# Layer 0 cross attention: one transfer instead of seven for the row of maxima, and the row scores of the next sequence begun half a step later

## The chip, the cores and the metric

The kernel runs on one core of a Trainium2 chip. The metric is the device time of one execution in microseconds (us), lower is better. The chip's engines are named as in the profile: PE (TensorE, with PEld for its weight loads), DVE (VectorE), ACT (ScalarE), POOL (GpSimd) and SP (SyncE, which here issues all transfers; SPq is its DMA queue).

## The reference

A decoder of two layers over x of 32 sequences x 56 tokens x 256 channels: a state-space block, a cross attention over a context of 32 x 1500 x 64, an FFN, then a self attention, a second cross attention and a mixture of experts, with a layer norm behind each. The change is in the first cross attention alone, which is, cut to its core:

```python
q_big = apply_rope(einsum('bshk,hkq->bshq', hidden_q @ Wq.T, w_kc_q))
kv_r  = apply_rope(kv_c)                       # 1500 rows of 64
scores = einsum('bhsr,bhlr->bhsl', einsum('bshq,hqr->bhsr', q_big, W_qr),
                                   einsum('bld,hdr->bhlr', kv_r, W_kr))
attn  = softmax(scores, axis=-1)               # 16 heads x 56 queries over 1500 keys
ctx_c = einsum('bhsl,bld->bhsd', attn, kv_r)
return (einsum('bhsd,hkd->bhsk', ctx_c, w_kc_kv) ...) @ Wo.T
```

## The kernel before

Weights of queries and keys are folded ahead of the stage, so that a query of a head is 64 numbers and the scores of one sequence are one product of 896 columns (16 heads x 56 queries) against 1500 keys, cut in 12 chunks of 125 keys. A loop goes over the 32 sequences; in iteration b the attention of sequence b runs beside the preparation of sequence b + 1.

**Attention of b.** Six steps u = 0 to 5, each of two key chunks. PE's `key_scores` (L1599, L1601) makes the scores of one chunk in two halves g of 448 columns, each of two matmuls into one of three PSUM banks. The second matmul takes in row MROW = 96 of `b_q`, which holds minus the maximum of each query, so that ACT's `exps` (L1053) has only to take the exponential into `b_pt`. A half may be begun when the exponential of three halves before has been taken (`b_exp`). PE's `values(u - 1)` (L1617) multiplies the keys with the exponentials of the step before, and `b_ones` with sums of pairs of them that POOL's `pair_sum` (L1318) makes gives the denominators (L1626). `context_out` on ACT (two copies, L929) empties both accumulators in step 1 of the next sequence; `values(0)` waits for it (`b_oev`). DVE's `reciprocals` (L714), SP's `spread` (8 transfers, L435) and DVE's `outputs` (L720) normalise.

**Preparation of b + 1.** In step 0 PE's `key_transposes` (L1570) turn the keys. ACT's `keys_out` (r = 0 and 1, three copies each) and `keys_doubled` write `b_khi`, DVE's `keys_rest` (L700) the rest `b_klo`. ACT has them in its order between the exponentials: exps(0), keys_out(0), exps(1), keys_out(1), keys_doubled, exps(2), context_out, exps(3). Then come the maxima: for each of 7 groups of 128 queries three products with 500 keys, the 21 "row scores" (L1585, in three PSUM banks in turn), each reduced by DVE (`maxima`, L706). `row_scores(k)` waits until DVE has reduced k - 3, and the first ones until `keys_rest` is done. `ROW_SLOTS` says where PE makes them: for each step three places, one between and behind the halves of its first chunk, one in the same places of its second chunk, one behind its values. The 7 x 3 maxima are reduced to 7 (L709), PE transposes them behind step 4 (`maxima_rows`, L1591) to 7 partitions x 128, ACT negates them into `b_mrow` (`rows_out`, L1044), and SP copies `b_mrow` into row 96 of `b_q` (`maxima_to_row`, L427) with seven transfers of 512 bytes, one for each partition. PE's step 0 of sequence b + 1 begins with a wait for all seven (`b_rld`).

SP's order in an iteration: keys_next (the load of a context, which waits for POOL's copy `keep_values`, L1308), maxima_to_row, spread. DVE's: keys_rest, outputs, maxima, reciprocals. Semaphores count up; each engine works its own list in order.

Of the kernel before, what the change touches and what calls it, by code (L numbers as in the profile page):

```python
# [12 lines left out]
F32 = mybir.dt.float32  # L13
# [5 lines left out]
NSEQ, S, D = 32, 56, 256  # L19
# [15 lines left out]
MROW = 96  # L35
NQ = H * S
QUART = NQ // 4
QT = NQ // 128
ROWS = 3 * QT
ROW_SLOTS = (((), (), ()), ((), (0, 1), (2, 3, 4)), ((5, 6), (7, 8), (9, 10, 11)), ((12, 13), (14, 15), (16, 17, 18)),  # L40
             ((19, 20), (), ()), ((), (), ()))
INTER = 704
FB = 6
HD = D // H
# [40 lines left out]
def build(nc, a, out, stages=6):  # L85
# [3 lines left out]
    def sb(name, shape, dt=F32):  # L89
        size = int(np.prod(shape[1:])) * (2 if dt == BF16 else 4)  # L90
        size = (size + 63) // 64 * 64
        h = nc.alloc_sbuf_tensor_at(name, shape, dt, offset=cursor[0])
        cursor[0] += size
        return h

    def sig(name, credit=0):
        s = Signal(nc, name, credit)
        if credit:
            rings.append(s)
        return s  # L100
# [79 lines left out]
    b_q = sb("b_q", [128, 2, NQ], F32R)  # L180
# [18 lines left out]
    b_mrow = sb("b_mrow", [QT, 128], F32R)  # L199
# [119 lines left out]
    b_rcp, b_spr, b_nrm, b_rld = sig("b_rcp"), sig("b_spr"), sig("b_nrm"), sig("b_rld")  # L319
# [45 lines left out]
    def _(sp):  # L365
# [23 lines left out]
        with sp.Fori(0, NS // 2) as i:  # L389
            for j in range(2):  # L390
                n = 2 * i + j
# [31 lines left out]
        def maxima_to_row(nb, nj):  # L423

            sp.wait_ge(b_row.sem, b_row.at(nb + 1))
            for i in range(QT):
                sp.dma_start(b_q[MROW:MROW + 1, nj, 128 * i:128 * i + 128].bitcast(F32), b_mrow[i:i + 1, :].bitcast(F32)).then_inc(b_rld.sem, 16)  # L427

        def spread(b):

# [7 lines left out]
        load_kv(0, 0)  # L438
        load_kv(1, 1)
        maxima_to_row(0, 0)  # L440
        keys_next(0, 0)
        maxima_to_row(1, 1)
        with sp.Fori(0, NSEQ // 2 - 2) as i:
            for j in range(2):
                b = 2 * i + j + 1
                keys_next(b, 1 - j)
                maxima_to_row(b + 1, j)
                spread(b - 1)
# [91 lines left out]
    def _(dve):  # L540
# [83 lines left out]
        with dve.Fori(0, NS // 2) as i:  # L624
            for j in range(2):
                n = 2 * i + j
# [67 lines left out]
        def keys_rest(b, j):  # L694
            for r in range(2):
                dve.wait_ge(b_ktev.sem, b_ktev.at(3 * b + r + 1))
                for par in range(2):
                    lo, hi = (t[64 * rows:64 * rows + 64, j, 6 * KP * r:6 * KP * r + 6 * KP].rearrange(
                        "p (m two k) -> p two m k", two=2, k=KP)[:, par, :, :] for t, rows in ((b_klo, 0), (b_khi, par)))
                    v.tensor_tensor(lo, ps[64 * par:64 * par + 64, r, 0:3 * KP].rearrange("p (m k) -> p m k", k=KP),  # L700
                                    hi.bitcast(F32), ALU.subtract).then_inc(b_klev.sem, 1)

        def maxima(b, j):
            for k in range(ROWS):
                dve.wait_ge(b_rmm.sem, b_rmm.at((ROWS + 3) * b + 2 + k + 1))
                v.tensor_reduce(b_mx3[:, j, k // 3, k % 3:k % 3 + 1], ps[:, k % 3, 0:4 * KP], AX.X, ALU.max  # L706
                                ).then_inc(b_mxd.sem, 1)
            dve.wait_ge(b_mxd.sem, b_mxd.at(ROWS * (b + 1)))
            v.tensor_reduce(b_mx[:, j, :], b_mx3[:, j, :, :], AX.X, ALU.max).then_inc(b_mxc.sem, 1)  # L709

        def reciprocals(b):

            dve.wait_ge(b_dev.sem, b_dev.at(b + 1))
            v.reciprocal(b_rec[:], b_ds[:]).then_inc(b_rcp.sem, 1)  # L714

        def outputs(b):

            dve.wait_ge(b_spr.sem, b_spr.at(128 * (b + 1)))
            mine = q_ctx[:, :, bass.ds(S * b, S)]
            v.tensor_tensor(mine, mine, b_rrep[:].rearrange("p (i s) -> p i s", s=S), ALU.mult).then_inc(b_nrm.sem, 1)  # L720
# [9 lines left out]
        with dve.Fori(0, NSEQ // 2 - 2) as i:  # L730
            for j in range(2):
                b = 2 * i + j + 2
                keys_rest(b + 1, 1 - j)
                outputs(b - 2)
                maxima(b + 1, 1 - j)
                reciprocals(b - 1)
        keys_rest(NSEQ - 1, 1)
        outputs(NSEQ - 4)
        maxima(NSEQ - 1, 1)
        for b in range(NSEQ - 3, NSEQ):  # L740
            reciprocals(b)
            outputs(b)
# [10 lines left out]
        with dve.Fori(0, NCH) as c:  # L753
# [8 lines left out]
            for s in range(TPC):  # L762
                t, j = TPC * c + s, s % 2
# [164 lines left out]
    def _(act):  # L928
# [44 lines left out]
        with act.Fori(0, NS // 2) as i:  # L973
            for j in range(2):
                n = 2 * i + j
# [5 lines left out]
        with act.Fori(0, NCH) as c:  # L981
            for s in range(TPC):
                t, j = TPC * c + s, s % 2
# [56 lines left out]
        def rows_out(nb, nj):  # L1040
            act.wait_ge(b_rmm.sem, b_rmm.at((ROWS + 3) * (nb + 1)))
            if not (isinstance(nb, int) and nb == 0):
                act.wait_ge(b_rld.sem, b_rld.at(16 * QT * nb))
            nc.scalar.activation(b_mrow[:], ps[0:QT, 2, 0:128], ACT.Copy, scale=-1.0).then_inc(b_row.sem, 1)  # L1044

        def exps(b, c):
# [388 lines left out]
    def _(pe):  # L1435
# [128 lines left out]
        def key_transposes(nb, nj):  # L1564
            pe.wait_ge(b_kvt.sem, b_kvt.at(nb + 1))
            take_waits()
            for r in range(2):
                for q in range(3):
                    c = 6 * r + 2 * q
                    ins = nc.tensor.transpose(ps[:, r, KP * q:KP * q + KP],  # L1570
                                              b_kv[:, nj, c:c + 2, :].rearrange("p c d -> p (c d)"), ident[0:KP, 0:KP])
                ins.then_inc(b_rmm.sem, 1)
# [15 lines left out]
        def maxima_rows(nb, nj):  # L1588

            pe.wait_ge(b_mxc.sem, b_mxc.at(nb + 1))  # L1590
            nc.tensor.transpose(ps[0:QT, 2, 0:128], b_mx[:, nj, :], ident[:]).then_inc(b_rmm.sem, 1)  # L1591

        def key_scores(b, j, c, rows=None):
            for g in range(2):
                pe.wait_ge(b_exp.sem, b_exp.at(2 * KC * b + 2 * c + g - 2))


                bank = ps[0:KP, 3 + (2 * c + g) % 3, 0:CHUNK]
                mm(bank, b_khi[:, j, KP * c:KP * c + KP],  # L1599
                   q_all[:, :, bass.ds(S * b, S)].rearrange("p (i g) s -> p g i s", g=2)[:, g, :, :], start=True, stop=False)  # L1600
                mm(bank, b_klo[:, j, KP * c:KP * c + KP],  # L1601
                   b_q[:, j, CHUNK * g:CHUNK * g + CHUNK], start=False, stop=True).then_inc(b_st.sem, 1)
                if rows:
                    row_scores(rows[0], rows[1], rows[2][g:g + 1])

        def values(b, u):

            n = STEPS * b + u
            pe.wait_ge(b_exp.sem, b_exp.at(4 * n + 4))
            if u == 0:  # L1610
                pe.wait_ge(b_kvc.sem, b_kvc.at(b + 1))
                if not (isinstance(b, int) and b == 0):
                    pe.wait_ge(b_oev.sem, b_oev.at(b))
                take_waits()
            for c in (2 * u, 2 * u + 1):
                for g in range(2):
                    ins = mm(ps[64 * g:64 * g + 64, 6, 0:CHUNK], b_kvr[:, c, :],  # L1617
                             b_pt[:, c % 4, CHUNK * g:CHUNK * g + CHUNK],
                             start=c == 0, stop=c == KC - 1, skip_group_check=True)
            ins.then_inc(b_pv.sem, 1)  # L1620
            pe.wait_ge(b_two.sem, b_two.at(n + 1))
            if u == 0 and not (isinstance(b, int) and b == 0):
                pe.wait_ge(b_dev.sem, b_dev.at(b))
                take_waits()
            for q in range(4):
                ins = mm(ps[32 * q:32 * q + 32, 7, 0:QUART], b_ones[:], b_sum[:, QUART * q:QUART * q + QUART],  # L1626
                         start=u == 0, stop=u == STEPS - 1, skip_group_check=True)
            ins.then_inc(b_den.sem, 1)

        def sequence(b, j, nb, first=False):  # L1630


            for u in range(STEPS):
                one, two, three = ROW_SLOTS[u] if nb is not None else ((), (), ())
                if u == 0:
                    pe.wait_ge(b_rld.sem, b_rld.at(16 * QT * (b + 1)))
                key_scores(b, j, 2 * u, (nb, 1 - j, one))
                if u == 0 and nb is not None:
                    key_transposes(nb, 1 - j)
                key_scores(b, j, 2 * u + 1, (nb, 1 - j, two))  # L1640
                if u:
                    values(b, u - 1)
                elif not first:
                    values(b - 1, STEPS - 1)
                row_scores(nb, 1 - j, three)
                if u == 4 and nb is not None:
                    maxima_rows(nb, 1 - j)
# [361 lines left out]
```

## Time and profile before

| | |
|---|---|
| Time, median of 3 runs | 2906.03 us (2903.24 to 2910.85) |
| The profiled execution: its own time | 2904.97 us |
| Its span, first to last instruction | 2903.2 us |
| Busy: PE / DVE / ACT / POOL | 2522.6 / 1654.2 / 1229.9 / 1442.8 us |
| Mean granted TensorE clock | 0.919 |
| First matmul of sequence 0 / of sequence 31 of the stage | 563.56 / 1613.38 us |

Span and starts are on the trace's own clock, from its first instruction; the time is 1.8 us more than the span. The granted clock is a share of 2.4 GHz; 0.50 is the level of 1.2 GHz. In a timeline row stand start and length of the group, engine, line, operation, what it writes and reads, the count, and in brackets the idle time of the engine ahead of it and what ended that. The first start of a group of matmuls is that of its first matmul; a matmul is pipelined, so the next starts ahead of its end.

### The profile page before, as it was taken

Reading aid. Unit: us, or ns where it says so; the run is one execution under the profiler, and the core shown is the slowest. Engines: PE = TensorE matmul, PEld = TensorE weight load, DVE = VectorE, ACT = ScalarE, POOL = GpSimd, SP = SyncE. Lnnn points to the kernel's source line nnn. Section 1 sums busy time; section 2 is a strip of 40 time slices with the busy share of each in tenths; the row PEclk is TensorE's granted clock in tenths of the full one; section 3 lists DMA queues with packets and bytes.
Section 4 is the critical chain, followed back from the end, with each engine's and each line's share of the span. In section 5 each row is a group of like instructions: output and inputs, shape, how many; then the busy total and the mean of one; then the engine's idle time right before and its main releaser. Section 6 shows DMA issues by size and latency. Waiting matters only on the chain. (4 is left out here: it accounts for less than half of the span.)

```text
span 2903.2 us, 53113 instructions
## 1 busy us (share of the span) xinstructions
PE 2522.6 (87%) x16744; PEld 1670.7 (58%) x16744; DVE 1654.2 (57%) x2550; ACT 1229.9 (42%) x2370; POOL 1442.8 (50%) x1198
## 2 busy tenths in 40 slices
PE   4256999699999999998999999899888759999997
PEld 1123666355555555554555565577666558888886
DVE  3998777555545555544555232466645466666665
ACT  3112222344445444444544211244334436676654
POOL 0452555466665666666566300244435336565664
PEclk8567999799999999999999999899979779999999
DMA  2352110000000000000000200000000035555554
GB/s 70 85 147 56 30 32 19 27 15 17 17 18 19 22 17 17 17 17 19 18 22 12 76 1 0 2 1 0 0 1 0 9 89 165 151 168 153 168 159 134
DMA packets 108105, 144.65 MB, mean 50 GB/s; under 512 B 26053, under 2 KB 82741, under 8 KB 108054
## 3 DMA queue, kind: packets, MB, share of 16 engines
q1 hardware_dynamic: 108054, 143.97, 17.7%
q8 instruction: 32, 0.52, 0.1%
q14 instruction: 19, 0.16, 0.0%
HBM read 134.14 MB, written 2.31 MB: 47 GB/s over the span
## 5 line engine op out<-in xcount | busy, mean ns | idle before, releaser
L1053 ACT ACTIVATE b_pt<-ps 125x448 f32<-125x448 f32 x768 | 393.2, 547 | 489.1 <-PE ps L1601 469.6
L1318 POOL TENSOR_TENSOR b_sum<-b_pt 125x448 f32<-125x448 f32 x384 | 439.6, 1165 | 213.5 <-PE ps L1626 192.0
L706 DVE TENSOR_REDUCE b_mx<-ps 128x1 f32<-128x500 f32 x672 | 405.1, 669 | 158.3 <-PE ps L1585 157.5
L1599 PE MATMUL ps<-q_all,b_khi 128*125 (+1 forms) x768 | 312.0, 406 | 72.7 <-DMA b_q<-b_mrow 72.5
L1617 PE MATMUL ps<-b_pt,b_kvr 125*64 125x448 f32 x1536 | 336.3, 559 | 3.8 <-issue 2.9
L1601 PE MATMUL ps<-b_q,b_klo 128*125 128x448 f32 x768 | 292.4, 381 | 0.0
L1417 POOL TENSOR_TENSOR e_gulo<-e_wgu,e_guhi 128x512 fp32r<-128x512 f32 x136 | 191.9, 1411 | 172.3 <-ACT e_guhi L929 170.9
L700 DVE TENSOR_TENSOR b_klo<-ps,b_khi 64x375 fp32r<-64x375 f32 x128 | 69.9, 546 | 358.2 <-ACT b_khi L929 356.2
L1585 PE MATMUL ps<-b_khi,b_q 96*128 96x500 f32 x672 | 256.6, 432 | 9.0 <-DVE b_klo L700 9.0
L1599 PEld LDWEIGHTS ps<-q_all,b_khi 128*125 128x125 f32 x768 | 151.0, 197 | 118.3 <-issue 89.9
L1876 PE MATMUL ps<-e_xhi,e_guhi 128*128 (+1 forms) x544 | 201.4, 370 | 10.4 <-issue 10.4
L1876 PE MATMUL ps<-e_xhi,e_gulo 128*128 (+1 forms) x544 | 200.9, 369 | 0.0
L1876 PE MATMUL ps<-e_xlo,e_guhi 128*128 (+1 forms) x544 | 200.7, 369 | 0.0
L1375 POOL TENSOR_TENSOR n_km<-n_kf,n_hm 128x448 f32<-128x448 f32 x128 | 115.7, 934 | 166.4 <-ACT n_kf L929 166.4
L1617 PEld LDWEIGHTS ps<-b_pt,b_kvr 125*64 125x64 f32 x1536 | 97.6, 139 | 160.4 <-issue 128.6
L905 DVE TENSOR_TENSOR e_hlo<-e_h,e_hhi 128x448 fp32r<-128x448 f32 x136 | 127.9, 941 | 87.7 <-ACT e_hhi L929 87.7
L1585 PEld LDWEIGHTS ps<-b_khi,b_q 96*128 96x128 f32 x672 | 120.7, 191 | 92.7 <-issue 39.6
L1484 PE MATMUL ps<-m_h,ident 96*96 96x448 f32 x128 | 83.0, 820 | 102.8 <-DVE m_h L634 102.7
L1422 POOL TENSOR_TENSOR e_dlo<-e_wd,e_dhi 128x256 fp32r<-128x256 f32 x136 | 145.1, 1067 | 52.7 <-ACT e_dhi L929 52.7
L1601 PEld LDWEIGHTS ps<-b_q,b_klo 128*125 128x125 f32 x768 | 152.3, 198 | 19.4
L676 DVE TENSOR_TENSOR a_prod<-ps,a_rope 96x448 f32<-96x448 f32 x256 | 141.7, 613 | 32.7 <-PE ps L1532 31.8
L1265 POOL TENSOR_TENSOR m_dbu<-m_du,m_bb 96x1792 f32<-96x1792 f32 x16 | 84.9, 5306 | 149.7 <-DVE m_du L623 90.6
(240 smaller groups left out, 4963.6 us busy)
## 6 DMA issues: line engine op xcount, KB each, us to landing
e_wgu<-in_W_exp SPq DMA_DIRECT2D x136, 256.0 KB, 2.8
e_tw<-route_rows SPq DMA_DIRECT2D x136, 224.0 KB, 3.3
e_wd<-in_W_exp SPq DMA_DIRECT2D x136, 128.0 KB, 2.5
b_kv<-in_ctx SPq DMA_DIRECT2D x32, 375.0 KB
m_bb<-bc_rows SPq DMA_DIRECT2D x16, 672.0 KB, 6.6
m_cc<-bc_rows SPq DMA_DIRECT2D x16, 672.0 KB, 4.6
b_rrep<-b_rec SPq DMA_DIRECT2D x256, 28.0 KB, 1.8
b_q<-b_mrow SPq DMA_DIRECT2D x224, 0.5 KB, 1.6
```

Source lines behind the costliest of these rows:

```text
L676: ins = v.tensor_tensor(a_prod[:, q, k, :].rearrange("p (b s) -> p b s", s=S), ps[0:HALFQ, 2 * q + half, 0:CHUNK].rearrange("p (b s) -> p ...
L706: v.tensor_reduce(b_mx3[:, j, k // 3, k % 3:k % 3 + 1], ps[:, k % 3, 0:4 * KP], AX.X, ALU.max).then_inc(b_mxd.sem, 1)
L905: v.tensor_tensor(e_hlo[:, j, :], e_h[:, j, :], e_hhi[:, j, :].bitcast(F32), ALU.subtract).then_inc(e_hl.sem, 1)
L1053: nc.scalar.activation(b_pt[:, c % 4, CHUNK * g:CHUNK * g + CHUNK], ps[0:KP, 3 + (2 * c + g) % 3, 0:CHUNK], ACT.Exp).then_inc(b_exp.sem, 1)
L1318: ins = p.tensor_tensor(b_sum[:, half], b_pt[:, 2 * u % 4, half], b_pt[:, 2 * u % 4 + 1, half], ALU.add)
L1417: p.tensor_tensor(e_gulo[:, j, :], e_wgu[:, j, :], e_guhi[:, j, :].bitcast(F32), ALU.subtract).then_inc(e_gul.sem, 1)
L1422: p.tensor_tensor(e_dlo[:, j, :], e_wd[:, j, :], e_dhi[:, j, :].bitcast(F32), ALU.subtract).then_inc(e_dl.sem, 1)
L1585: mm(ps[:, r, 0:4 * KP], b_q[0:MROW, nj, 128 * i:128 * i + 128], b_khi[0:MROW, nj, 4 * KP * r:4 * KP * r + 4 * KP], start=True, stop=True) ...
L1599: mm(bank, b_khi[:, j, KP * c:KP * c + KP], q_all[:, :, bass.ds(S * b, S)].rearrange("p (i g) s -> p g i s", g=2)[:, g, :, :], start=True, ...
L1601: mm(bank, b_klo[:, j, KP * c:KP * c + KP], b_q[:, j, CHUNK * g:CHUNK * g + CHUNK], start=False, stop=True).then_inc(b_st.sem, 1)
L1617: ins = mm(ps[64 * g:64 * g + 64, 6, 0:CHUNK], b_kvr[:, c, :], b_pt[:, c % 4, CHUNK * g:CHUNK * g + CHUNK], start=c == 0, stop=c == KC - 1 ...
L1876: ins = mm(ps[:, 2 * w + j, 0:CHUNK], m, x, start=n == 0, stop=n == len(parts) - 1)
```

## The change

The seven transfers become one, from 7 partitions of 128 elements to one partition of 896, and the semaphore counts follow. The row scores begin behind the values of step 1 instead of in its second chunk: step 1 has 3 of them instead of 5, and step 4 has 4 instead of 2. DVE does `outputs` behind `maxima` instead of ahead of it.

```diff
-ROW_SLOTS = (((), (), ()), ((), (0, 1), (2, 3, 4)), ((5, 6), (7, 8), (9, 10, 11)), ((12, 13), (14, 15), (16, 17, 18)),
-             ((19, 20), (), ()), ((), (), ()))
+ROW_SLOTS = (((), (), ()), ((), (), (0, 1, 2)), ((3, 4), (5, 6), (7, 8, 9)), ((10, 11), (12, 13), (14, 15, 16)),
+             ((17, 18), (19, 20), ()), ((), (), ()))
...
             sp.wait_ge(b_row.sem, b_row.at(nb + 1))
-            for i in range(QT):
-                sp.dma_start(b_q[MROW:MROW + 1, nj, 128 * i:128 * i + 128].bitcast(F32), b_mrow[i:i + 1, :].bitcast(F32)).then_inc(b_rld.sem, 16)
+            sp.dma_start(b_q[MROW:MROW + 1, nj, :].rearrange("p (i n) -> p i n", n=128).bitcast(F32),
+                         b_mrow[:].bitcast(F32)).then_inc(b_rld.sem, 16)
...
                 keys_rest(b + 1, 1 - j)
+                maxima(b + 1, 1 - j)
                 outputs(b - 2)
-                maxima(b + 1, 1 - j)
                 reciprocals(b - 1)
         keys_rest(NSEQ - 1, 1)
+        maxima(NSEQ - 1, 1)
         outputs(NSEQ - 4)
-        maxima(NSEQ - 1, 1)
...
-                act.wait_ge(b_rld.sem, b_rld.at(16 * QT * nb))
+                act.wait_ge(b_rld.sem, b_rld.at(16 * nb))
...
-                    pe.wait_ge(b_rld.sem, b_rld.at(16 * QT * (b + 1)))
+                    pe.wait_ge(b_rld.sem, b_rld.at(16 * (b + 1)))
```

## Rows read from the trace of the kernel before

**Rows 1.** Waits from 563 to 1640 us: total, times, longest.

```profile
PE ps L1599 <- DMA b_q<-b_mrow: 72.5, 32, 5.9
PE ps L1585 <- DVE b_klo L700: 5.3, 8, 1.9
```

**Rows 2.** Windows: length, busy time and count of PE, PEld, DVE, ACT, POOL; granted clock, DMA.

```profile
597.47:1613.38 1015.91, 944.43 (x5160) 522.88 (x5160) 526.05 (x839) 500.38 (x1020) 621.57 (x537) 0.96 0.06 18
937.52:971.42 33.90, 31.74 (x173) 17.37 (x173) 17.22 (x28) 16.50 (x34) 20.94 (x19) 0.95 0.06 18
768.48:801.83 33.35, 30.45 (x172) 16.49 (x173) 17.75 (x28) 16.52 (x34) 20.72 (x19) 1.00 0.06 19
1478.49:1511.71 33.22, 30.45 (x172) 16.47 (x173) 17.80 (x28) 16.51 (x34) 20.55 (x19) 1.00 0.06 18
```

**Rows 3.** Timeline around the start of the sequence at 937.52.

```profile
931.86 4.31 SPq L427 DMA_DIRECT2D b_q<-b_mrow  x7
934.74 0.59 PE L1626 MATMUL ps<-b_sum,b_ones 125*32 125x224 f32 x8
937.52 0.47 PE L1599 MATMUL ps<-q_all,b_khi 128*125 x1 [2.19 <-DMA b_q<-b_mrow]
939.62 0.57 PE L1601 MATMUL ps<-b_q,b_klo 128*125 128x448 f32 x1
```

**Rows 4.** Timeline, steps 0 and 1 of the sequence that begins at 971.42.

```profile
972.18 0.98 ACT L1053 ACTIVATE b_pt<-ps 125x448 f32<-125x448 f32 x2 [4.49 <-PE ps L1601]
975.54 0.59 PE L1626 MATMUL ps<-b_sum,b_ones 125*32 125x224 f32 x8
976.88 0.84 ACT L929 ACTIVATE b_khi<-b_khi 64x750 fp32r<-64x750 f32 x1
977.74 0.98 ACT L1053 ACTIVATE b_pt<-ps 125x448 f32<-125x448 f32 x2
978.06 0.49 PE L1585 MATMUL ps<-b_khi,b_q 96*128 96x500 f32 x1 [0.52 <-DVE b_klo L700]
978.61 0.55 ACT L929 ACTIVATE q_ctx<-ps 128x448 f32 x1
979.41 1.72 PE L1617 MATMUL ps<-b_pt,b_kvr 125*64 125x448 f32 x8 [0.18 <-issue]
```

**Rows 5.** Timeline, steps 3 and 4 of the same sequence.

```profile
987.89 4.19 DVE L706 TENSOR_REDUCE b_mx<-ps 128x1 f32<-128x500 f32 x7 [1.59 <-PE ps L1585]
...
989.60 0.37 PE L1599 MATMUL ps<-q_all,b_khi 128*125 x1
...
990.23 0.37 PE L1599 MATMUL ps<-q_all,b_khi 128*125 x1
...
995.37 0.37 PE L1599 MATMUL ps<-q_all,b_khi 128*125 x1
...
995.77 0.37 PE L1599 MATMUL ps<-q_all,b_khi 128*125 x1
...
998.45 0.28 PE L1591 MATMUL ps<-ident,b_mx 128*7 128x128 f32 x1
...
998.70 2.25 POOL L1318 TENSOR_TENSOR b_sum<-b_pt 125x448 f32<-125x448 f32 x2 [1.27 <-PE ps L1626]
```

**Rows 6.** DMA issues: tile, count, KB each, median us from issue to landing.

```profile
b_rrep<-b_rec SPq DMA_DIRECT2D x256, 28.0 KB, 1.8
b_q<-b_mrow SPq DMA_DIRECT2D x224, 0.5 KB, 1.6
```

**Rows 7.** Line L720 (`outputs`): durations in ns, min/median/max.

```profile
L720 DVE TENSOR_TENSOR q_ctx<-q_ctx,b_rrep x32: 624/1148/1587, 639.0 to 1651.7; 128x448 f32 x28, 128x448 f32<-128x448 f32 x4
```

**Rows 8.** Timeline, start of sequence 0 and step 0 of sequence 31.

```profile
558.06 4.40 SPq L427 DMA_DIRECT2D b_q<-b_mrow  x7
...
563.56 0.74 PE L1599 MATMUL ps<-q_all,b_khi 128*125 128x448 f32 x1 [5.88 <-DMA b_q<-b_mrow]
...
1618.60 0.59 PE L1626 MATMUL ps<-b_sum,b_ones 125*32 125x224 f32 x8
```

## The prediction

> **What bounds the kernel now.** I read the page for the share of each engine, the waits of the cross attention, the timeline over three sequences, and windows of one sequence each, for their length and clock. PE sets the stage's pace: between the starts of sequence 1 and sequence 31 PE is busy 944 of 1016 us [rows 2]. Its one large wait is the one the change is aimed at: 72.5 us in 32 waits for the transfers of the row of maxima, 5.9 ahead of sequence 0 and (72.5 - 5.9) / 31 = 2.15 ahead of each other one [rows 1]. The timeline shows why: the seven transfers are issued over 4.31 us from 931.86, the last at about 935.6, and it lands 1.6 later [rows 3, 6]. PE has ended step 5 by about 935.3 and begins again at 937.52 [rows 3].
>
> The windows show a second loss. Most sequences have a mean granted clock of 0.95, and their second half of step 0 runs at 1.2 GHz (one matmul takes 0.57 us at 939.62, against 0.37 at full clock) [rows 2, 3, 5]. The clock falls behind 24 of these 31 waits. In the other seven it stays at 1.00, from the one at 768.48 to the one at 1478.49 [rows 2]. At 0.95 about 0.05 x 33.9 = 1.7 us of full-clock work is lost, yet a sequence at 1.00 is only 33.90 - 33.3 = 0.6 us shorter, where 33.3 is the mean of 33.35 and 33.22 [rows 2]. Something else takes back 1.1 us, and the seven undisturbed sequences show what: ACT's chain. From the sequence's start at 971.42 ACT works without a pause from its first exponential (972.18) over the keys to `keys_doubled` (976.88, 0.84), exps(2) at 977.74 and the copy of the context at 978.61 to 979.16. PE, at the end of step 0 about 976.1, waits 0.52 us for `b_klo`, which hangs on the same copies, and begins values(0) at 979.41, 0.25 behind ACT's copy [rows 4]. So values(0) comes 7.99 us behind the sequence's start however fast PE is.
>
> **The change, part by part.**
>
> *The transfer.* ACT's copy ends where SP issues at 931.86; one issue takes 4.31 / 7 = 0.62 us and a 0.5 KB transfer lands 1.6 us after its issue, one of 28 KB 1.8 [rows 3, 6]. The merged one has 3.5 KB, between the two, so 1.6 to 1.8 below any extra; I take 1.7, and it lands at 933.6, before PE gets there (935.3) with 1.7 us to spare. The whole wait goes: -2.15 per sequence. If this cover were gone, each us of landing beyond it would be a us per sequence. The Trainium skill (DMA: Bandwidth & Descriptors, Rules for kernel authors) puts it that transfers under 64 KB pay mostly overhead and are to be merged, and gives about 2 us as a transfer's fixed cost; by that it lands at 933.9, and the sum is the same.
>
> *What is late next.* The clock has no 2.15 us wait to fall behind, so I take every sequence as one of the seven at 1.00: 33.3, not the mean (1613.38 - 597.47) / 30 = 33.86 [rows 2]. ACT's chain starts 0.76 behind PE's start as before (ACT is free 3 us earlier: it idled 4.49 ahead of its first exponential), so values(0) stays at 7.99 [rows 4]. PE now has no row scores to make in that time, and waits instead: it may begin the last half of chunk 3 only when the first exponential of exps(2) is taken (977.74 + 0.5), so about 1.0 us there and 0.5 ahead of values(0). These are new waits in the records, but no new time.
>
> *The row scores.* Step 1 has two fewer, step 4 two more. In step 1 they stood in time that PE waits for ACT: no gain. In step 4 they lie on PE's path. Two halves with a row score between start 990.23 - 989.60 = 0.63 apart, without one 995.77 - 995.37 = 0.40 [rows 5]: 0.23 each, +0.46 per sequence. The bounds are 0 (other waits of step 4 take them in) and 0.46 + 0.29 for one more wait on DVE's reduction; I take 0.46. The maxima are ready later: seven reductions in a row take 4.19 us from 987.89, in step 3; the same pattern one step later (995.37 - 989.60 = 5.77) ends at 997.85, with L709 at 998.1, and PE comes to the transpose at 998.45 + 0.46 = 998.9 [rows 5]. Covered by 0.8 us; with that gone, each 0.6 us reduction would cost its length.
>
> *DVE's order.* `outputs` (0.62 alone, up to 1.59) [rows 7] goes behind the maxima and pushes the reciprocal and the 8 spread transfers back by as much; but they now stand behind one row transfer instead of seven, which gives 3.7 us. The next load of a context waits for POOL's copy, 5 us into the next sequence. Nothing on the path: 0. `outputs` now runs beside POOL's `pair_sum`, 998.70 to 1000.95 [rows 5], needed some 1.3 us later. The Trainium skill (SBUF — State Buffer, on the shared port pair) says that a DVE operation with two SBUF inputs and a GpSimd operation that reads SBUF shut each other out. The spread 624 to 1587 ns of L720 agrees; by it `pair_sum` is 0.6 us later, still hidden, and without it the sum is the same.
>
> *The sum.* A sequence: 33.3 - 2.15 + 0.46 = 31.6, so 30 x (33.86 - 31.6) = 67.8 (with 33.86 - 31.6 = 2.26). Start of sequence 0: issued at 558.06, awaited until 563.56; six issues of 4.40 / 7 go, 3.8 [rows 8]. Sequence 0 itself: 2.15 - 0.46 = 1.7. Sequence 31 has no keys to prepare, so the clock there costs in full: its denominators start at 1618.60, 5.22 behind 1613.38; undisturbed, and with transposes that sequence 31 lacks, it is 975.54 - 971.42 = 4.12. At least 1.1 is lost there, and I take the 1.7 of above [rows 4, 8]. Together 75.0 us. The profiled execution took 2904.97, so 2830; the median of the runs is 1.1 above it, so **2831 us**, 2.6% less. The end of the stage (last reciprocal, 8 transfers, projection) is untouched.
>
> **Rivals.**
>
> *A. The clock falls behind the new wait.* PE idles about 1.5 us of the 2 us ahead of values(0). For it: in most sequences the clock fell behind 2.15 us of idling. Against: behind the 0.52 + 0.18 us of the seven it did not fall [rows 4]. A low stretch then lies in steps 1 and 2, where PE is the bound, and costs the 1.7 us of above in full, as it does in sequence 31. In every sequence it would be 31 x 1.7 = 53: 2884. In a third of them, 2849.
>
> *B. Slower: the merged transfer moves its seven pieces one after another.* Its destination is a single partition, which none of the 0.5 KB transfers of before had with more than one piece. The place is PE's wait at a sequence's start. At 1.6 us for each piece it lands 11.2 us after its issue at 931.86 + 0.46, at 943.5, against 937.5 now: +6.0 per sequence, some 190 us, so 3090. It decides from a landing of 5.2 us on (937.5 less 932.3); below 3 us nothing is lost. Against: a 28 KB transfer over many partitions lands in 1.8 [rows 6]. The Trainium skill (DMA: Bandwidth & Descriptors, on the semaphore and the number of engines) says that the engines used are the largest number up to 16 that divides the outermost dimensions of both sides. Here both are 7, so seven engines and no such row of pieces.
>
> *C. It doesn't shorten the sequence.* Something else is ready only when the seven transfers have landed, as POOL's last `pair_sum` or its cast of the queries. The timeline has none: both are needed 4 us into the sequence or later. The time is then within a few us of 2906.
>
> **How the numbers follow.** The forecast, with the clock at 1.00 in nearly all sequences: 0.76, range 2817 (row scores of step 4 free, 31 x 0.46 less) to 2843 (an extra 0.29 per sequence and the 3 us by which the runs differ). A, in any larger share: 0.18. B 0.03. C 0.03. What tells a change from none for this kernel is about 0.3%, 9 us. Faster: 0.94, same 0.03, slower 0.03. The range takes in A up to some six in ten sequences: 2816 to 2866.
>
> **What would show it.** In the profile after: no wait of L1599 for b_mrow except ahead of sequence 0, some 1.7 us; sequences of 31.6 us; values(0) 8.0 us behind the sequence's start, with new PE idle ahead of L1601 or L1599 and L1617 released by ACT; L1585's waits for b_klo gone; the granted clock of the stage near 1.00. Clock at 0.95 per sequence with the low stretch behind values(0) says A; a landing of several us says B. I would be wrong if ACT's chain did not stay at 7.99 us: were values(0) free to come at PE's own pace, about 1.3 us more per sequence would be gained, some 40 us; I see nothing that shortens the chain.

## The result, and the profile after

The changed kernel takes 2834.84 us (median of 4 runs, 2830.32 to 2837.99), the kernel before 2907.62 in the same session: a ratio of 0.975, interval 0.973 to 0.977. The forecast was 2831, which is 2.6% less where 2.5% was measured.

PE's waits in the loop of the stage, in the kernel after (total, times, longest), are other ones than in [rows 1]:

```profile
PEld ps L1599 <- ACT b_pt L1053: 40.9, 60, 1.2
PE ps L1599 <- ACT b_pt L1053: 23.4, 30, 0.8
PE ps L1617 <- ACT q_ctx L929: 12.5, 30, 0.5
```

The wait for the row of maxima is gone in this stretch (590 to 1530 us). It has been replaced by two waits for ACT in each sequence, 23.4 / 30 = 0.78 and 12.5 / 30 = 0.42 us long by the rows of PE; the row of PEld is the weight load ahead of the first of the two matmuls. The prediction had about 1.0 and 0.5. The windows of the loop and of one sequence, with the columns of [rows 2]:

```profile
594.83:1541.44 946.61, 910.72 (x5164) 494.99 (x5161) 509.61 (x839) 499.07 (x1020) 615.06 (x536) 1.00 0.06 19
910.37:941.88 31.51, 30.36 (x177) 16.50 (x173) 17.01 (x28) 16.63 (x34) 20.67 (x18) 1.00 0.07 19
```

Thirty sequences take 946.61 us, 31.55 each, where they took 1015.91, and the granted clock is 1.00 instead of 0.96. It does not fall once in these thirty. The timeline of the sequence that begins at 910.37 shows the row's transfer and the chain of ACT, as [rows 3] and [rows 4] did:

```profile
906.96 0.77 SPq L426 DMA_DIRECT2D b_q<-b_mrow  x1
909.86 0.59 PE L1626 MATMUL ps<-b_sum,b_ones 125*32 125x224 f32 x8
910.37 0.47 PE L1599 MATMUL ps<-q_all,b_khi 128*125 x1
...
914.49 0.59 PE L1626 MATMUL ps<-b_sum,b_ones 125*32 125x224 f32 x8
915.77 0.83 ACT L929 ACTIVATE b_khi<-b_khi 64x750 fp32r<-64x750 f32 x1
916.63 0.98 ACT L1053 ACTIVATE b_pt<-ps 125x448 f32<-125x448 f32 x2
917.23 0.47 PE L1599 MATMUL ps<-q_all,b_khi 128*125 x1 [0.75 <-ACT b_pt L1053]
917.50 0.55 ACT L929 ACTIVATE q_ctx<-ps 128x448 f32 x1
918.30 1.72 PE L1617 MATMUL ps<-b_pt,b_kvr 125*64 125x448 f32 x8 [0.40 <-ACT q_ctx L929]
```

PE goes from the denominators into the next sequence in 0.51 us (909.86 to 910.37), against 2.78 in [rows 3]. Then values(0) starts 918.30 - 910.37 = 7.93 us behind the sequence's start, as it did before in the sequences in which the clock did not fall (7.99 in the one of [rows 4]), though PE had nothing of its own to do for more than 1 us of them.

The start of the stage and of its last sequence, as in [rows 8]:

```profile
560.69 0.90 SPq L426 DMA_DIRECT2D b_q<-b_mrow  x1
562.72 0.73 PE L1599 MATMUL ps<-q_all,b_khi 128*125 128x448 f32 x1 [2.42 <-DMA b_q<-b_mrow]
...
1541.44 0.46 PE L1599 MATMUL ps<-q_all,b_khi 128*125 128x448 f32 x1
...
1545.07 0.58 PE L1626 MATMUL ps<-b_sum,b_ones 125*32 125x224 f32 x8
```

### The profile page after: what moved, and what is told of

It is laid out like the page before. It is cut to its first block and busy times, and to the rows that moved or that the text cites. A ratio compares the mean times of both kernels' runs of the same rounds, so it can differ in the third digit from the quotient of the medians.

```text
span 2834.5 us, 52921 instructions
## 1 busy us (share of the span) xinstructions
PE 2496.5 (88%) x16744; PEld 1647.1 (58%) x16744; DVE 1638.8 (58%) x2550; ACT 1228.7 (43%) x2370; POOL 1437.9 (51%) x1198
## 5 line engine op out<-in xcount | busy, mean ns | idle before, releaser
L1318 POOL TENSOR_TENSOR b_sum<-b_pt 125x448 f32<-125x448 f32 x384 | 432.8, 1147 | 241.7 <-PE ps L1626 223.8
L1599 PE MATMUL ps<-q_all,b_khi 128*125 (+1 forms) x768 | 300.5, 391 | 28.0 <-ACT b_pt L1053 25.5
L1601 PE MATMUL ps<-b_q,b_klo 128*125 128x448 f32 x768 | 281.1, 366 | 0.0
L1876 PE MATMUL ps<-e_xhi,e_guhi 128*128 (+1 forms) x544 | 202.0, 371 | 10.4 <-issue 10.4
L1599 PEld LDWEIGHTS ps<-q_all,b_khi 128*125 128x125 f32 x768 | 143.3, 187 | 80.7 <-ACT b_pt L1053 45.7
L676 DVE TENSOR_TENSOR a_prod<-ps,a_rope 96x448 f32<-96x448 f32 x256 | 141.7, 613 | 32.9 <-PE ps L1532 31.9
L1601 PEld LDWEIGHTS ps<-b_q,b_klo 128*125 128x125 f32 x768 | 144.1, 188 | 19.0
```

The costliest lines, as they stand in the source:

```text
L676: ins = v.tensor_tensor(a_prod[:, q, k, :].rearrange("p (b s) -> p b s", s=S), ps[0:HALFQ, 2 * q + half, 0:CHUNK].rearrange("p (b s) -> p ...
L1318: ins = p.tensor_tensor(b_sum[:, half], b_pt[:, 2 * u % 4, half], b_pt[:, 2 * u % 4 + 1, half], ALU.add)
L1599: mm(bank, b_khi[:, j, KP * c:KP * c + KP], q_all[:, :, bass.ds(S * b, S)].rearrange("p (i g) s -> p g i s", g=2)[:, g, :, :], start=True, ...
L1601: mm(bank, b_klo[:, j, KP * c:KP * c + KP], b_q[:, j, CHUNK * g:CHUNK * g + CHUNK], start=False, stop=True).then_inc(b_st.sem, 1)
L1876: ins = mm(ps[:, 2 * w + j, 0:CHUNK], m, x, start=n == 0, stop=n == len(parts) - 1)
```

## The experiments

Each has 5 runs, E2 has 9 and E7 has 12, beside 14 to 17 runs of the kernel before. Differences below are between medians, the ratio is to the kernel before. Its own median was 2907.6 beside the changed kernel and E5 to E7, and 2905.1 beside E1 to E4, so 2.5 us of a difference across the two groups can be theirs. "Sequence us" is read from the profiled execution.

| kernel | median us | ratio (interval) | sequence us |
|---|---|---|---|
| changed kernel | 2834.8 | 0.975 (0.973 to 0.977) | 31.55 |
| E1 transfer alone | 2817.3 | 0.970 (0.968 to 0.972) | 31.08 |
| E2 row scores and order alone | 2913.2 | 1.003 (1.002 to 1.004) | 33.7 or 34.7 |
| E3 keys_doubled later | 2808.8 | 0.966 (0.965 to 0.968) | 30.7 |
| E4 DVE's old order | 2835.3 | 0.976 (0.974 to 0.977) | 31.55 |
| E5 and the context's copy earlier | 2790.7 | 0.960 (0.958 to 0.962) | 30.2 |
| E6 four transfers | 2849.4 | 0.979 (0.977 to 0.981) | 31.9 |
| E7 E3 with seven transfers | 2917.4 | 1.003 (1.001 to 1.004) | 32.9 or 34.4 |

### E1. The merged transfer alone

The edit is the part of the change's diff on `maxima_to_row` and the counts of `b_rld`; `ROW_SLOTS` and DVE's order are those of before.

> The merged transfer alone; row scores and DVE's order as in the kernel before. Theory (PE's wait goes, ACT's chain holds values(0) at 8.0 us behind the sequence's start, and row scores 0 and 1 stand in time that PE waits for ACT anyway): a sequence of 33.3 - 2.15 = 31.1 us, 0.4 shorter than the changed kernel's 31.5, so about 12 us below it, near 2822; the granted clock stays at 1.00; PE waits some 0.5 us for b_klo ahead of row score 0 in every sequence. Rival (the moved row scores are what makes the gain possible, since the wait for b_klo takes the place of the one removed): slower than the changed kernel, by up to 0.5 us per sequence, near 2850.

It took 2817.3, 17.5 less than the changed kernel; 30 x 0.47 = 14 of it are in the sequences (31.08 against 31.55). The timeline of one of its sequences, which begins at 903.76:

```profile
903.76 0.47 PE L1599 MATMUL ps<-q_all,b_khi 128*125 x1
...
910.35 0.49 PE L1585 MATMUL ps<-b_khi,b_q 96*128 96x500 f32 x1 [0.48 <-DVE b_klo L700]
910.90 0.55 ACT L929 ACTIVATE q_ctx<-ps 128x448 f32 x1
911.14 0.40 PE L1585 MATMUL ps<-b_khi,b_q 96*128 96x500 f32 x1
911.71 0.60 PE L1617 MATMUL ps<-b_pt,b_kvr 125*64 125x448 f32 x2 [0.17 <-issue]
```

PE makes two row scores here and waits 0.48 us for `b_klo`, and still values(0) starts 7.95 behind the sequence's start. The two row scores are free in this place, and the wait for `b_klo` is too: values(0) starts 0.26 behind the end of ACT's copy (910.90 + 0.55 = 911.45), as it does in the changed kernel (0.25), where PE has no row score there. The rival falls: the moved row scores are no part of the gain, they cost 0.47 us in each sequence. (E1 differs in DVE's order too, which E4 shows to be worth nothing.)

### E2. The moved row scores and DVE's order alone

The edit is the rest of the diff, with seven transfers.

> The moved row scores and DVE's new order alone, with the seven transfers of the kernel before. Theory: PE's wait of 2.15 us and the fall of the clock behind it stay. Where the clock falls, values(0) of before came at 8.6 us because of PE, so that two row scores less there give back the 0.46 they cost in step 4; where it doesn't fall, they cost 0.46. Together 0 to 14 us slower than before, most likely 3, near 2910. Rival (the moved row scores gain by themselves): 2890 or less.

It took 2913.2, by the ratio 0.3% or 9 us more than before: inside the 0 to 14 expected, 3 above the likeliest. Two neighbouring sequences, with the columns of [rows 2]:

```profile
631.43:666.16 34.73, 32.00 (x172) 17.88 (x173) 17.02 (x28) 16.85 (x34) 20.59 (x19) 0.95 0.07 19
666.16:699.83 33.67, 30.38 (x172) 16.47 (x173) 17.02 (x28) 16.62 (x34) 20.63 (x19) 1.00 0.06 18
```

A sequence at full clock takes 33.67, 0.4 more than the 33.3 of [rows 2], as expected. One with a fall takes 34.7, not 33.9: I had thought that the fall's cost and the moved row scores would cancel, and they add. That the whole is only 9 us slower is because the clock fell behind 12 of 31 waits, not behind 24. So the expected 3 to 14 us were met by luck: one term was wrong, and the number of falls made up for it.

The term was wrong because a fall doesn't always lie where it lies in [rows 3]. There the clock is still full at the sequence's first L1601 and low at the third; in other sequences of the kernel before it is low from the first on. One of each, and one of E2:

```profile
937.82 0.36 PE L1601 MATMUL ps<-b_q,b_klo 128*125 128x448 f32 x1
734.80 0.57 PE L1601 MATMUL ps<-b_q,b_klo 128*125 128x448 f32 x1
734.27:768.48 34.21, 31.91 (x172) 17.81 (x173) 17.25 (x28) 16.73 (x34) 20.94 (x19) 0.95 0.06 18
```

```profile
631.96 0.57 PE L1601 MATMUL ps<-b_q,b_klo 128*125 128x448 f32 x1
```

The early fall costs 34.21 - 33.3 = 0.9 us in the kernel before where the later one costs 0.6, as PE is then late with the scores that ACT's chain begins with: values(0) comes 8.88 behind the start. All twelve falls of E2 are early ones. Its sequence of 34.7 is the 34.2 of before and 0.46 for the row scores.

### E3. keys_doubled behind context_out

```diff
             for u in range(STEPS):
                 if u == 5 and nb is not None:
                     rows_out(nb, nj)
-                if u == 1 and nb is not None:
-                    keys_doubled(nb, nj)
                 exps(b, 2 * u)
...
                     context_out(b - 1)
+                if u == 1 and nb is not None:
+                    keys_doubled(nb, nj)
                 exps(b, 2 * u + 1)
```

> The changed kernel with ACT's keys_doubled (0.83 us) moved from ahead of exps(2) to behind context_out, ahead of exps(3). Theory (ACT's chain sets when values(0) begins): values(0) comes 0.83 us earlier, at 7.1 us, a sequence takes 30.7 us instead of 31.5, and the time falls by 30 x 0.83 = 25 us to about 2810. Rival (PE's own pace or POOL's copy of the keys holds values(0)): no change against 2835.

It took 2808.8, 26 less than the changed kernel where 25 was expected. In the sequence that begins at 900.16:

```profile
900.16 0.47 PE L1599 MATMUL ps<-q_all,b_khi 128*125 x1
...
905.56 0.98 ACT L1053 ACTIVATE b_pt<-ps 125x448 f32<-125x448 f32 x2
...
906.42 0.55 ACT L929 ACTIVATE q_ctx<-ps 128x448 f32 x1
...
907.23 1.72 PE L1617 MATMUL ps<-b_pt,b_kvr 125*64 125x448 f32 x8 [0.40 <-ACT q_ctx L929]
907.25 0.83 ACT L929 ACTIVATE b_khi<-b_khi 64x750 fp32r<-64x750 f32 x1
```

values(0) starts at 7.07, 0.86 earlier. Taking 0.83 us off ACT's chain takes as much off the sequence: the chain is the bound of this part, shown by its removal and not by the waits alone. By the order of the waits this placing pays only with the moved row scores: those that PE makes ahead of values(0) in the old slots wait for the keys that this copy writes, and would now wait behind it, which is behind the start of values(0) (907.25 against 907.23). That is argued, and was not run.

### E4. DVE's old order

The edit puts `outputs` ahead of `maxima` again in the changed kernel, in the loop and behind it.

> The changed kernel with outputs ahead of maxima on DVE, as before. Theory (DVE's order lies on no path): the same as the changed kernel, within 3 us of 2835. Rival (outputs ahead of the maxima holds back the reductions, or its neighbour pair_sum): slower by up to 0.6 us per sequence, 2853.

It took 2835.3, the same. Line L720 in the changed kernel, and in this one (durations in ns, min/median/max):

```profile
L720 DVE TENSOR_TENSOR q_ctx<-q_ctx,b_rrep x32: 616/624/1506, 653.0 to 1578.2; 128x448 f32 x28, 128x448 f32<-128x448 f32 x4
```

```profile
L720 DVE TENSOR_TENSOR q_ctx<-q_ctx,b_rrep x32: 626/1268/1505, 632.6 to 1577.7; 128x448 f32 x28, 128x448 f32<-128x448 f32 x4
```

The order halves the operation's median and gains nothing.

### E5. The context's copy between the halves of exps(2)

In addition to E3, ACT empties the context's accumulator (q_ctx) behind the first half of exps(2), and that of the sums where it was:

```diff
-                exps(b, 2 * u)
+                exps(b, 2 * u, (lambda: values_out(b - 1)) if u == 1 and not (isinstance(b, int) and b == 0) else None)
...
-                    context_out(b - 1)
+                    sums_out(b - 1)
```

> The run with keys_doubled moved (2809), and ACT's copy of the context between the two halves of exps(2) instead of behind both; the copy of the sums stays behind them. Theory (ACT's chain still sets values(0), by the copy that PE awaits 0.40 us for): values(0) 0.4 us earlier, at 6.7 us; but POOL's pair_sum of step 1 now ends only 0.7 us ahead of the denominators that need it and hangs on the load of the context, so 0.3 to 0.4 us per sequence, 9 to 12 us less, near 2798. Rival (PE's own pace is reached, or POOL takes over at once): no change against 2809.

It took 2790.7, 18 less than E3, more than the 9 to 12 expected. Its profile has 30.24 us per sequence, 0.45 less, which is 14 us. The rest is within what runs of one kernel differ by. POOL's `pair_sum`, which was to take up to 0.1 us of the gain back, holds up nothing: PE does not wait for it in any of the thirty sequences. PE is now busy without a gap, as the profile counts it, in this window of 906 us:

```profile
594.00:1500.00 906.00, 905.93 (x5153) 493.96 (x5152) 509.82 (x839) 500.52 (x1018) 613.03 (x536) 1.00 0.07 20
```

So PE's own pace is all but reached. This is the fastest of the kernels.

### E6. Four transfers instead of one

```diff
-            sp.dma_start(b_q[MROW:MROW + 1, nj, :].rearrange("p (i n) -> p i n", n=128).bitcast(F32),
-                         b_mrow[:].bitcast(F32)).then_inc(b_rld.sem, 16)
+            for i, k in ((0, 2), (2, 2), (4, 2), (6, 1)):
+                sp.dma_start(b_q[MROW:MROW + 1, nj, 128 * i:128 * (i + k)].rearrange("p (i n) -> p i n", n=128).bitcast(F32),
+                             b_mrow[i:i + k, :].bitcast(F32)).then_inc(b_rld.sem, 16)
```

> The changed kernel with the row in four transfers (2, 2, 2 and 1 partitions) instead of one. Theory (the transfers are hidden while the last lands before PE has ended step 5, 3.4 us behind the first issue): the fourth is issued 1.9 to 2.3 us behind the first and lands 1.6 to 2.0 later, so PE waits 0.1 to 0.9 us per sequence, too short for the clock to fall: 3 to 28 us slower than 2835, most likely 15, near 2850. Rival (each transfer removed gains its share, whatever the cover): three of the six removed issues come back, half of 72 us, 2871.

It took 2849.4, 14.5 more than the changed kernel where 15 was expected. One sequence's start:

```profile
914.24 2.45 SPq L427 DMA_DIRECT2D b_q<-b_mrow  x4
...
918.03 0.46 PE L1600 MATMUL ps<-q_all,b_khi 128*125 x1 [0.31 <-DMA b_q<-b_mrow]
```

PE waits 0.31 us here and 0.28 on average in the thirty sequences, which take 0.35 more, and the clock does not fall in any of them. That is 10.4 of the 14.5 us. In the profiled executions the rest is in sequence 0: it starts 2.1 later (564.82 against 562.72) and takes 2.0 more, most of it since the clock falls in it once, behind a wait for ACT and not for the transfers:

```profile
572.83 0.47 PE L1600 MATMUL ps<-q_all,b_khi 128*125 128x448 f32 x1 [1.70 <-ACT b_pt L1054]
...
573.44 2.95 PE L1618 MATMUL ps<-b_pt,b_kvr 125*64 125x448 f32 x8
```

The eight products take 2.95 us where they take 1.72 at full clock. In the changed kernel the same wait is 2.11 us long, and the clock stays full behind it. So the rival falls (2849 and not 2871), and the mechanism is the expected one, but that the number came out to the microsecond is luck. Going from seven to four gives four fifths of the gain (58 of 73 us), for it is not each transfer that costs but what of the last one's landing stands out behind PE's step 5. Three would end an issue, 0.6 us, sooner and would be hidden by this measure; that was not run.

### E7. Seven transfers with keys_doubled later

The edit is E3 with the seven transfers of before, so E2 with ACT's chain 0.83 us shorter.

> Seven transfers as before, with the moved row scores, DVE's new order and keys_doubled later: the run of row scores and order (2913) with ACT's chain 0.83 us shorter. Theory (PE's wait stays, and where the clock falls behind it, ACT's chain had hidden part of what that costs): sequences at full clock gain 0.83, those with a fall less, together 12 to 25 us below 2913, near 2893. Rival (ACT's chain counts only where the transfers don't): no change against 2913.

It took 2917.4, no faster than E2's 2913.2: not the 12 to 25 us less that I expected. Two neighbouring sequences show why it isn't the rival either:

```profile
875.40:908.23 32.83, 30.25 (x172) 16.49 (x173) 17.02 (x28) 16.74 (x34) 20.56 (x19) 1.00 0.06 19
908.23:942.65 34.42, 31.83 (x173) 17.59 (x173) 17.02 (x28) 16.96 (x34) 20.69 (x19) 0.95 0.06 18
```

At full clock a sequence takes 32.83, 0.84 less than E2's 33.67, just what the chain gave up. With a fall it takes 34.42, 0.3 less than E2's 34.73. So a fall costs 1.6 us here and 1.0 in E2: with a shorter chain of ACT less of the clock's cost is hidden. (The moved row scores have no part in it, as an early fall costs 0.9 in the kernel before.) And the clock fell behind 27 of the waits instead of 12. The shorter chain and the dearer, more frequent falls cancel.

The counts are those of one execution each, and differ between executions too: the profiled one of E2 is the fastest of its nine (2909.15, mean clock 0.926, the others down to 0.922), that of E7 the slowest of its twelve (2923.3, 0.913, the others up to 0.919). The clocks of the two kernels don't overlap, so E7 has the more falls as far as the mean clock tells, but 12 against 27 overstates it. Why the number of falls differs between three kernels with nearly the same wait of 2.15 us no run settles. What the three share is that behind each of these waits the clock may fall; in the thirty sequences of the kernels without the wait it never does.

## Why the prediction was right

Its steps against the trace, in the prediction's own order:

- **The wait goes.** PE enters the next sequence 0.51 us behind its denominators. The transfer's landing was taken as 1.7 us from issue; where it can be seen, ahead of sequence 0, PE starts 562.72 - 560.69 = 2.03 behind it. The merged transfer is some 0.3 slower than one of the seven (by the same count 1.7: the last of them issued at about 561.8, PE at 563.56). This term was too small, and so the wait ahead of sequence 0 is 2.42 us where the prediction's list of signs had some 1.7. Inside the loop the transfer is issued 3.41 us ahead of PE's start (906.96 to 910.37), which leaves 1.4 to spare, and E6 shows where the cover ends. Rival B, seven pieces one after another and a landing 11 us behind the issue, falls with the same 2.03; rival C falls with the time. The Trainium skill's roughly 2 us as the fixed cost of a transfer (SBUF — State Buffer, The DMA setup-cost knee) is nearer to the 2.03 than the 1.7 taken from the rows.
- **The clock.** Taken as 1.00 in all sequences; it is in the thirty. Rival A, a fall behind the new waits of 0.8 and 0.4 us, did not come about in any of the thirty. The price of a fall was read from one sequence as 0.6; over the 23 falls inside the loop it is 0.5 to 1.0, by where the fall lies (E2). The sum went by the mean of 33.86, so nothing hung on it. Rival A remained the prediction's chief risk and no row of before could have excluded it.
- **ACT's chain holds values(0) at 7.99 us.** It came at 7.93. E1 and E3 show that it is the chain: adding two row scores ahead of values(0) changes nothing, taking 0.83 us from the chain takes 0.86. The prediction's "I see nothing that shortens the chain" was wrong: E3 and E5 do, and what they gain together, 31.55 - 30.24 = 1.31 us per sequence and 44 us in all, is what it had put on it (1.3 and some 40).
- **The row scores cost 0.46.** The difference between E1 and the changed kernel is 0.47 us per sequence. E2 shows the same as 33.67 against 33.3.
- **DVE's order costs nothing.** So by E4. One thing was wrong in its working: `outputs` was to run beside `pair_sum`, but in the loop it ends ahead of it. L720's median fell from 1148 ns [rows 7] to 624, so it is the old place in which the two met. Two meetings of before:

```profile
910.30 0.62 DVE L720 TENSOR_TENSOR q_ctx<-q_ctx,b_rrep 128x448 f32 x1
910.31 2.72 POOL L1318 TENSOR_TENSOR b_sum<-b_pt 125x448 f32<-125x448 f32 x2
...
1214.15 2.62 POOL L1318 TENSOR_TENSOR b_sum<-b_pt 125x448 f32<-125x448 f32 x2
1214.19 1.59 DVE L720 TENSOR_TENSOR q_ctx<-q_ctx,b_rrep 128x448 f32 x1
```

  Where L720 starts 0.01 us ahead it takes the 0.62 that it takes alone, and the two sums 2.72 instead of 2.25 [rows 5]; where it starts 0.04 behind it takes 1.59. So the one that comes second pays. That agrees with the Trainium skill's rule on the shared port pair (SBUF — State Buffer, Who interferes with whom), that a DVE operation with two SBUF inputs contends with a GpSimd one that reads SBUF.
- **The sum.** By parts, predicted and measured in the profiled executions: 30 sequences 67.8 and 1015.91 - 946.61 = 69.3; start of sequence 0, 3.8 and 5.50 - 2.03 = 3.5; sequence 0, 1.7 and 1.8; sequence 31, 1.7 and 5.22 - 3.63 = 1.6. Together 75.0 and 76.2. The span fell by 68.7 only: everything ahead of the first issue took 2.6 us more (560.69 against 558.06) and what follows the denominators of sequence 31 took 4.8 more, in code that the change doesn't touch. The runs of one kernel lie up to 8 us apart, so this is about what the measurement leaves open, and the medians differ by 72.8.

The prediction said little of what the change could have been without its second half. By its own terms the moved row scores were a loss of 0.46 us per sequence with nothing on the other side, and E1 confirms it: 2817 with the transfer alone. What the move does is to make E3 possible, by the argument there, and E3 gives 26 us back for the 14 that the move costs. Whether E5's earlier copy alone, on top of E1, comes as low was not run.

## What to carry to other kernels

When a wait is removed, ask which chain is next, and measure it from a fixed point: here seven undisturbed sequences showed that values(0) never came sooner than 7.9 us behind the start, however fast PE was, and of the forecast and the seven expectations six met the median within 5 us, two of them (E2 and E6) partly by luck. Work put ahead of such a point is free as long as it fits (E1), work moved behind it is paid; so a move that "avoids a wait" can be a loss although the wait disappears. A series of small transfers costs only what of its last landing stands out, so count back from the one who waits before merging them.

## What the runs showed of the hardware that I had not expected

A fall of the granted clock has no fixed price. It costs 0.5 to 1.0 us in the thirty sequences of the kernel before, by where in the sequence it lies, 1.0 in E2, and 1.6 in E7 and in sequence 31 of the kernel before, where little or nothing of another engine's chain hides it. In how many sequences it falls behind nearly the same wait of 2.15 us (24, 12 and 27 of 31 in the profiled executions) changed with edits that had nothing to do with that wait, and E7 came out 16 to 29 us above what was expected of it. Nor does the length of the wait decide: behind one of 1.70 us in sequence 0 of E6 the clock fell, behind one of 2.11 in the same place of the changed kernel it stayed.
